# A graph layer with experts on one core: scattering each node's row to its sorted place between the row tiles

**Profiler page.** How to read it: one execution, slowest core, us unless ns; L and a number is a source line. 1 busy time by engine, 2 the same in 40 slices (tenths; PEclk the granted TensorE clock), 3 DMA queues, 4 the chain that set the end, 5 groups by cost and what they waited for, 6 DMA issues and landing times. The chain is left out here.

```text
span 2592.7 us, 34376 instructions
## 1 busy us (share of the span) xinstructions
PE 2014.8 (78%) x8653; PEld 1543.0 (60%) x8704; DVE 1497.8 (58%) x3029; ACT 590.8 (23%) x1505; POOL 1253.2 (48%) x1251
## 2 busy tenths in 40 slices
PE   5996776776676776776777666665999999999995
PEld 4674444454454554554454445554888788888884
DVE  8863777777777878788888757771122112212111
ACT  3642211111111111111111103332222222222221
POOL 6103666666766667777777725773112121211221
PEclk8997878888888888888888887667999999999997
DMA  8423444444444444444444416653332232232224
GB/s 275 173 99 95 124 117 117 116 119 126 131 116 114 122 120 125 130 128 132 124 126 129 125 50 189 194 168 89 68 66 37 66 70 35 37 68 37 66 37 119
DMA packets 159743, 283.78 MB, mean 109 GB/s; under 512 B 29162, under 2 KB 118228, under 8 KB 158868
## 3 DMA queue, kind: packets, MB, share of 16 engines
q0 software_dynamic: 71312, 179.36, 27.5%
q1 hardware_dynamic: 80012, 83.93, 10.3%
q10 hardware_dynamic: 8312, 19.39, 2.1%
HBM read 214.44 MB, written 74.53 MB: 111 GB/s over the span
## 5 line engine op out<-in xcount | busy, mean ns | idle before, releaser
L791 POOL DMA_INDIRECT hbuf<-table,recb x847 | 805.9, 952 | 328.9 <-issue 322.6
L852 PE MATMUL psum<-msg,ident 128*128 128x256 f32 x1840 | 550.9, 460 | 284.4 <-DVE msg L1025 284.4
L852 PEld LDWEIGHTS psum<-msg,ident 128*128 128x128 f32 x1840 | 425.8, 236 | 417.0 <-DVE msg L1025 315.8
L1442 POOL DMA_INDIRECT acc<-yo,id_now x104 | 161.4, 1552 | 637.0 <-DVE yo L1715 609.8
L1505 PE MATMUL psum<-f_xT,fw 128*128 128x256 f32 x1664 | 380.6, 388 | 30.1 <-issue 14.7
L1505 PEld LDWEIGHTS psum<-f_xT,fw 128*128 128x128 f32 x1664 | 323.1, 195 | 80.3 <-issue 19.1
L1014 DVE SCALAR_TENSOR_TENSOR prod<-psum,hd 128x1024 f32<-128x1024 f32 x230 | 281.4, 1224 | 153.9 <-PE psum L843 123.7
L1515 PE MATMUL psum<-fw,hT 128*128 128x256 f32 x1664 | 367.8, 380 | 0.0
L1515 PEld LDWEIGHTS psum<-fw,hT 128*128 128x128 f32 x1664 | 312.8, 190 | 39.6
L1556 ACT ACTIVATE hT<-psum,fb 128x256 f32<-128x256 f32 x416 | 194.9, 473 | 598.9 <-PE psum L1505 538.6
L1017 DVE TENSOR_REDUCE al<-prod 128x32 f32<-128x1024 f32 x230 | 280.6, 1220 | 7.9
(11 more groups left out here) (310 smaller groups left out, 2293.5 us busy)
## 6 DMA issues: line engine op xcount, KB each, us to landing
xr<-xs SPq DMA_DIRECT2D x53, 260.0 KB, 2.7
hbuf<-table,recb POOLq DMA_INDIRECT x847, 2.8
fw<-in_w ACTq DMA_DIRECT2D x12, 1024.0 KB, 7.3
table<-tab SPq DMA_DIRECT2D x49, 136.0 KB, 1.7
recs<-rec ACTq DMA_DIRECT2D x3, 2216.0 KB, 8.1
xnd<-xn SPq DMA_DIRECT2D x49, 128.0 KB, 1.8
xrow<-xnd SPq DMA_DIRECT2D x49, 128.0 KB, 2.2
q2d<-qsq SPq DMA_DIRECT2D x49, 128.0 KB, 1.9
```

Source lines behind the costliest of these rows:

```text
L791: pool.indirect_dma_start(hbuf[:, b, s, :], None, table, bass.IndirectOffsetOnAxis(ap=rec_i[:, b, s, REC // 2 - 1:REC // 2], axis=0)).then ...
L852: mm = pe.matmul(AC[:, 0:C], ident[:], msg[:, k % 2, s, :], start=(k == 0 and s == 0), stop=False, skip_group_check=True)
L1442: pool.indirect_dma_start(acc, bass.IndirectOffsetOnAxis(ap=id_now[:, r:r + 1], axis=0), yo[:, r, :], None, compute_op=ALU.add).then_inc(s ...
```

**Old kernel.**

| what | value |
|---|---|
| median of three runs | 2594.17 us |
| the profiled execution: time, span | 2594.44 us, 2592.7 us |
| mean granted TensorE clock | 0.875 |
| busy PE, PEld | 78%, 60% |
| busy DVE, ACT, POOL | 58%, 23%, 48% |
| gathers of source rows on GpSimd | 847, busy 805.9 us, mean 952 ns |
| GpSimd busy in 800 to 1200 us | 283.48 of 400 us |
| VectorE busy in 800 to 1200 us | 322.43 of 400 us |
| last instruction of GpSimd's gathers starts | 1512.40 us |

**Reference program.**

```python
xn = _layernorm(x)
h = (xn @ W.T).reshape(n, H, D)                      # H = 8, D = 32
h_src, h_dst = h[src], h[dst]
alpha = einsum('ehd,hd->eh', h_src, a_src) + einsum('ehd,hd->eh', h_dst, a_dst)
enc = relu(edge_attr @ edge_W.T + edge_b).reshape(-1, H, D)
alpha = leaky(alpha + sum(enc * h_dst, axis=-1))     # slope 0.2
attn = exp(alpha - amax[dst]) / segment_sum(exp(alpha - amax[dst]), dst)[dst]
out = segment_sum(h_src * attn[..., None], dst)
# a node's own row is h_dst: the same for all edges that end in it
```

**Patch.** Four things. `tab` has four buffers instead of two. Once `place_i` is known, GpSimd scatters each row of `tab` to its sorted place in a new DRAM table `hperm`; rows of tiles 0 to 23, made before the places are known, are loaded back from `table` by SyncE (`own`) and scattered in between, one old tile behind each new one. The edge tiles load own rows from `hperm` by a plain transfer on SyncE instead of GpSimd's indirect one. And GpSimd starts the first eight slots of a tile when the first two groups of tile t - 2 are weighed, and waits for the rest of that tile only before the further groups.

```diff
+TR, OLD, MEET = 4, 24, 39
...
-                tab = sb("tab", [P, 2, ROW], ctx=hs)
+                tab = sb("tab", [P, TR, ROW], ctx=hs)
+                own = sb("own", [P, TR, ROW], ctx=hs)
...
                             sp.wait_ge(xn_ready, t + 1)
                             sp.dma_start(xnd[t * P:t * P + P, :], xn[:, t % 4, :]).then_inc(st_xn[t % 4], 16)
                             sp.wait_ge(tab_ready, t + 1)
-                            sp.dma_start(table[t * P:t * P + P, :], tab[:, t % 2, :]).then_inc(st_tab[t % 2], 16)
-                        for i in range(2):
-                            sp.wait_ge(st_tab[i], 16 * ((NT - 1 - i) // 2 + 1))
+                            sp.dma_start(table[t * P:t * P + P, :], tab[:, t % TR, :]).then_inc(st_tab[t % TR], 16)
+                            r = t - OLD + TR
+                            if 0 <= r < OLD:
+                                sp.wait_ge(st_tab[r % TR], 16 * (r // TR + 1))
+                                after(sp, st_old[r % TR], 16 * (r // TR))
+                                sp.dma_start(own[:, r % TR, :], table[r * P:r * P + P, :]).then_inc(ld_own[r % TR], 16)
+                        for i in range(TR):
+                            sp.wait_ge(st_tab[i], 16 * ((NT - 1 - i) // TR + 1))
                         for i in range(4):
                             sp.wait_ge(st_xn[i], 16 * ((NT - 1 - i) // 4 + 1))
 
...
                                 pool.wait_ge(blk_ready, t // NC + 1)
                             pool.indirect_dma_start(rows[:, t, :], None, blocks,
                                                     bass.IndirectOffsetOnAxis(ap=blki[:, t:t + 1], axis=0)).then_inc(ld_rows[t // NC], 16)
-                        pool.wait_ge(degs_ready, 1)
-                        pool.partition_all_reduce(dmax[:], degs[:], P, bass.bass_isa.ReduceOp.max).then_inc(dmax_ready, 1)
+
+                        def place_rows(t, rows, done):
+                            pool.indirect_dma_start(hperm, bass.IndirectOffsetOnAxis(ap=place_i[:, t:t + 1], axis=0),
+                                                    rows, None).then_inc(done, 16)
+
+                        pool.wait_ge(place_known, 1)
+                        for t in range(OLD, NT):
+                            if t == MEET:
+                                pool.wait_ge(degs_ready, 1)
+                                pool.partition_all_reduce(dmax[:], degs[:], P, bass.bass_isa.ReduceOp.max).then_inc(dmax_ready, 1)
+                            pool.wait_ge(tab_ready, t + 1)
+                            place_rows(t, tab[:, t % TR, :], st_new[t % TR])
+                            r = t - OLD
+                            if r < OLD:
+                                pool.wait_ge(ld_own[r % TR], 16 * (r // TR + 1))
+                                place_rows(r, own[:, r % TR, :], st_old[r % TR])
+                        for i in range(TR):
+                            pool.wait_ge(st_old[i], 16 * ((OLD - 1 - i) // TR + 1))
+                            pool.wait_ge(st_new[i], 16 * ((NT - 1 - OLD - i) // TR + 1))
 
                     @block.tensor
                     def _(pe):
...
                             s = t - 2
                             if 0 <= s < NT:
                                 act.wait_ge(h_mm, s + 1)
-                                after(act, st_tab[s % 2], 16 * (s // 2))
-                                act.copy(tab[:, s % 2, :], HP[s % 2]).then_inc(tab_ready, 1)
+                                after(act, st_tab[s % TR], 16 * (s // TR))
+                                after(act, st_new[s % TR], 16 * ((s - OLD) // TR))
+                                act.copy(tab[:, s % TR, :], HP[s % 2]).then_inc(tab_ready, 1)
                                 act.wait_ge(m_mm, s + 1)
                                 act.copy(xm[:, s, :], MP[s % 2]).then_inc(m_added, 1)
 
...
                         ch.run(v.tensor_copy(place_i[:], pos))
+                        v.sem_inc(place_known, 1)
...
                         def load(t, b):
                             sp.dma_start(xrow[:, b, :], xnd[bass.ds(t * P, P), :]).then_inc(ld_xn[b], 16)
 
+                        def load_own(t, b):
+                            sp.dma_start(hd[:, b, :], hperm[bass.ds(t * P, P), :]).then_inc(ld_hd[b], 16)
+
                         def store(t, b):
                             after(sp, oo_ready, t + 1)
                             sp.dma_start(aggs[bass.ds(t * P, P), :], oo[:, b, :]).then_inc(st_oo[b], 16)
 
                         def tile(t, b):
+                            if not is_last(t):
+                                after(sp, hd_used, t)
+                                load_own(t + 1, 1 - b)
                             if not is_at(t, 0):
                                 store(t - 1, 1 - b)
                             after(sp, q_ready, t + 1)
...
                                 after(sp, g_mm, t)
                                 load(t + 1, 1 - b)
 
+                        load_own(0, 0)
                         load(0, 0)
                         steps(sp, NT, tile)
                         store(NT - 1, (NT - 1) % 2)
...
                     def _(pool):
                         def fetch_tile(t, b):
                             pool.indirect_dma_start(recb[:, b, :], None, recs, bass.IndirectOffsetOnAxis(
-                                ap=stg[:, b, 1:2], axis=0)).then_inc(ld_rec[b], 16)
-                            pool.indirect_dma_start(hd[:, b, :], None, table, bass.IndirectOffsetOnAxis(
-                                ap=stg[:, b, 0:1], axis=0)).then_inc(ld_hd[b], 16)
+                                ap=stg[:, b, :], axis=0)).then_inc(ld_rec[b], 16)
 
                         def gather(b, s):
                             pool.indirect_dma_start(hbuf[:, b, s, :], None, table, bass.IndirectOffsetOnAxis(
...
                         def tile(t, b):
                             n = groups_of(pool, t)
                             lead = pool.value_load(info[0:1, bass.ds(t, 1), 3], min_val=0, max_val=GS - 1)
-                            if not (isinstance(t, int) and t < 2):
-                                gate(pool, msg_ready, groups_before(pool, t - 1), passed)
+                            older = None if isinstance(t, int) and t < 2 else groups_before(pool, t - 2)
+                            if older is not None:
+                                gate(pool, msg_ready, older + 2, passed)
                             gate(pool, ld_rec[b], 8 * (t - b) + 16, passed)
                             for s in range(GS - 1):
                                 with pool.If(lead < s + 1):
...
                                 if not is_at(t, 0):
                                     gate(pool, ld_h[1 - b], rows_upto(pool, t - 1), passed)
                                     gate(pool, rec_turned, 2 * t, passed)
-                                    gate(pool, hd_used, t, passed)
                                 fetch_tile(t + 1, 1 - b)
+                            if older is not None:
+                                gate(pool, msg_ready, groups_before(pool, t - 1), passed)
+
                             def further(k):
                                 with pool.If(n > k):
                                     for s in range(GS * k, GS * k + GS):
...
                                 turned(t + 1, 1 - b)
                             if not (is_last(t) or is_at(t, NT - 2)):
                                 after(act, ld_rec[b], 8 * (t - b) + 16)
-                                after(act, ld_hd[b], 8 * (t - b) + 16)
                                 stage(t + 2, b)
                             after(act, al_ready, t + 1)
                             after(act, g_mm, t - 1)
```

More of the change, by code:

```diff
@@ L152, in gps_kernel @@
     xnd = nc.dram_tensor("xnd", [NP, C], F32).ap()
+    hperm = nc.dram_tensor("hperm", [NP, ROW], F32).ap()
     xs = nc.dram_tensor("xs", [X * XCAP * FT, XW], F32).ap()
@@ L187, in gps_kernel @@
         place_i = sb("place_i", [P, NT], I32)
-        fetch = sb("fetch", [P, NT + 1, 2], I32)
+        fetch = sb("fetch", [P, NT + 1, 1], I32)
         info = sb("info", [P, NT, 6], I32)
@@ L270, in gps_kernel @@
                      "degs_ready", "dmax_ready"), hs)
-                att_cast, att_rest, src_ready, st_rec, st_front = recycled(
-                    ("att_cast", "att_rest", "src_ready", "st_rec", "st_front"), hs)
+                att_cast, att_rest, src_ready, st_rec, st_front, place_known = recycled(
+                    ("att_cast", "att_rest", "src_ready", "st_rec", "st_front", "place_known"), hs)
                 (var_ready, sd_ready, norm_ready, xn_ready, xt_mm, xt_ready, h_mm, m_mm, tab_ready, m_added) = recycled(
@@ L277, in gps_kernel @@
                 ld_x = recycled([f"ld_x{i}" for i in range(NC)], hs)
-                st_tab = recycled([f"st_tab{i}" for i in range(2)], hs)
+                st_tab = recycled([f"st_tab{i}" for i in range(TR)], hs)
```

(8 more changed lines are left out.)

**Predicted.** In the edge tiles VectorE and TensorE, not GpSimd, were taken to set the pace. The terms -7 - 1 - 4 + 5 + 1.7, about -5.3 us, gave 2,589 us, with a range of 2,577 to 2,603 us.

**Outcome.** New time over old: 1.007, so slower.

The kernel after takes 2614.46 us (median of 10 runs, 2611.09 to 2621.01), beside 2594.93 us for the kernel before (10 runs, 2591.83 to 2605.29). The ratio of the means is 1.007, with a 95% interval of 1.0054 to 1.0085: slower by about 18 us (the medians lie 19.5 us apart), and above the 2,603 us at which the forecast range ended.

A forecast was written before the change was run, and what follows sets the result against it.

The forecast's parts named there:

- The hand-over: End of the row tiles: the last scatter must land before the stage ends, a loss of 1.7 us.
- SyncE's wait for a scatter: Row tile 24: SyncE's wait delays a normalised store and the normalisation from 138.04 to near 142; about 5 us lost.
- The ring of four for `tab`: Row tiles: four buffers remove ScalarE waits of 3.21 and 1.9 us for table stores, a gain of about 4 us.
- The large edge tiles: Last three large edge tiles, where GpSimd issues without a gap: one indirect transfer less and earlier gathers gain about 7 us.
- the first tile: First edge tile: one indirect transfer less on GpSimd and earlier gathers give about 1 us.
- GpSimd doesn't set the pace in most edge tiles: Edge tiles: VectorE and TensorE set the pace, so 1.25 us less per tile mostly makes GpSimd idle longer.
- own rows come in time: Edge tiles: the own rows' load lands about 1 us before the product that reads it, so little loss.
- The rival of the forecast: Own rows 0.3 us late at 48 tile boundaries, SyncE's stall 8 us: about 2,606 us; slower by over 0.2% had chance 0.2.

**Why the prediction was wrong.**

The kernel got slower by 0.7%, about 18 us (medians 2614.46 and 2594.93 us), where 2,589 us was forecast. The main cause is what the scatters (GpSimd's indirect stores of each row to its sorted place) do to the end and the middle of the row tiles: the hand-over to the edge tiles grew by 9.9 us and the row tiles by 7.8 us (9.6 us of stall, less 1.8 us won ahead of it), and the edge tiles gave only 4.9 us back. Without the scatters and without SyncE's reloads of the old rows for them, own rows read by the same kind of load in node order, the kernel took 2595.15 us in one execution; with GpSimd also made to arrive late it took 2594.66 us, 0.9986 of the kernel before beside it (0.9972 to 1.0001).

- **The hand-over: the step that failed most.** The forecast gave the end of the row tiles 1.7 us, for the last scatter to land. The hand-over from ScalarE's last copy there to its first instruction of the edge tiles grew by 9.9 us, from 4.3 to 14.1 us. Most of it is one wait: SyncE stood 9.1 us where all engines meet at the stage's end, 0.4 us before. The runs take the 9.9 us apart: 1.2 us for three more rounds of clearing semaphores (the hand-over takes 5.5 us with 11 rounds and GpSimd long done; the kernel after with 8 rounds has 13.0 instead of 14.1 us), 2.2 us because GpSimd is late (7.7 us when it only waits for the last row), 3.4 us that come with scatters made earlier in the stage (11.1 us with the last one 10 us back), and 3.0 us when the last one is issued as the stage ends. Before, GpSimd had ended its part at 183 us, and whatever its end costs was hidden behind 38 us of other engines' work. What GpSimd does in the 3.4 us, and whether the reloads have a part in them, no run shows.
- **SyncE's wait for a scatter.** The mechanism was forecast rightly: SyncE waits at row tile 24, the store of the normalised rows stands behind it, and ScalarE waits for that store. The normalisation started at 140.98 us (forecast near 142). That this first delay came out so near is in part luck: two scatters stood before it and not three, and the store's own 2.3 us to land had no term. The size of the whole was not right: 5 us stood in the sum (4 us, by its own delay from 138.04 to 142), and the stall cost 9.6 us, counted from the moment the sorted places are known to the end of the row tiles (96.0 us, 86.4 us before). With nothing changed but this wait moved four tiles back that stretch took 86.5 us, and the ratio fell from 1.007 to 1.0032. So the scatters' traffic costs this stage nothing that can be seen; the order on SyncE does. Three things were missed. SyncE waited for a scatter not once but 18 times, and behind the first gap of 12.4 us came two of 4.8 and 5.4 us; TensorE stood idle for rows twice, 6.8 us in all (0.7 us before). The scatters were taken at 1.25 us each, but beside VectorE's element-wise operations of 2.66 us they took 2.26 to 3.08 us. And TensorE, idle for want of rows, fell to a granted clock of 0.51 in the next 10 us; with the wait moved it stayed at 1.00.
- **The ring of four for `tab`.** A gain of 4 us was forecast from two waits of 3.21 and 1.9 us. The waits went, but with neither scatters nor reloads the row tiles ended only 1.9 us earlier than before (219.8 for 221.7 us). Two profiles with the same row tiles can differ by that much (221.7 and 223.5 us with two buffers), so the gain is about 2 us and not sharp. A wait of ScalarE was taken for time of the stage: while it waited for the 3.21 us, at 119 to 123 us, TensorE was busy throughout.
- **The large edge tiles.** About 7 us were forecast there and 1 us at the first tile; all the edge tiles together gained 4.9 us in the two profiles, and 2.5 to 7.8 us by all pairs of the eight. The last tile still waits 4.77 us for its gathers (5.47 before). GpSimd issues without a gap from 1457.5 us to the end of them, so there one transfer of 1.25 us less per tile is what it can gain. The early start of eight gathers shows no gain: alone in the kernel before it left the edge tiles at 1332.2 us (1330.1 before) and the waits for gathered rows at 18.3 us (15.8).
- **That GpSimd doesn't set the pace in most edge tiles, and that own rows come in time**, held. 49 transfers of 1.25 us left GpSimd, 61 us, and 4.9 us of them came back. VectorE waited for own rows four times, 4.9 us in all, the longest 1.6 us. The rival of the forecast, late own rows at most boundaries and a stall of 8 us, had the second half right in kind, if too small, and the first wrong.
- **The stages behind** are 3.2 us longer in the profile after (1039.9 for 1036.7 us). In the eight profiles this stretch lies between 1032.4 and 1041.8 us. The two kernels with own rows fetched by GpSimd have 1036.7 and 1032.4 us in it, the six others 1035.6 to 1041.8 us; whether part of it belongs to the change stays open.

On slow scatters beside VectorE, the Trainium skill (SBUF — State Buffer, SBUF: two separate sides) says that GpSimd and VectorE share a port pair as an exclusive lock, which VectorE takes in certain modes, and with two inputs in SBUF against a GpSimd operation that reads SBUF. The trace agrees for the four long VectorE operations: 0.8 us behind the end of each, one of four scatters in a row ended. It doesn't for the operations with two inputs in SBUF on 128x896 floats that follow (7 in 8.52 us): four scatters that began from 148.31 to 152.11 us took 0.96 us each beside them. That the port is the cause, no run here shows.

On the clock, the Trainium skill (TensorE: Matmul & The Clock Gate, Part 1: The HAM clock gate) says that TensorE runs at 1.2 GHz after idling and at 2.4 GHz once busy. The granted clock of 0.51 behind the gap agrees, and 1.00 with the gap taken away.

**What to carry to other kernels.**

Before an engine that ends a stage early is given work up to the stage's end, look at what its end costs: a hand-over between stages is paid by whoever comes last, and here it went from 4.3 to 14.1 us. Don't put a wait for the slow part of a side path (a scatter) in front of a store of the main path on the same in-order queue: ask which buffer stands behind it, and move the wait back by the depth of the ring; here that took the rest of the stage from 96.0 back to 86.5 us. A transfer taken from an engine that isn't the bottleneck gives back only what the bottleneck had waited for it: 4.9 of 61 us here.

**What the runs showed of the hardware that was not expected.**

- An indirect scatter of 128 rows of 1,088 bytes occupies GpSimd 0.96 us, but 2.26 to 3.08 us beside VectorE operations on 128x2401 floats of 2.66 us. Beside the mask operations on 128x1764 floats, of 2.0 us, two took 2.78 and 2.12 us.
- The end of a stage costs more when GpSimd arrives last (2.2 us), and more again when it has issued scatters in it and SyncE reloads for them (3.4 us, with the last scatter 10 us back). The cost sits in the meeting of the engines before the first clearing: 0.4 us with GpSimd long done, then 2.5, 6.4 and 9.1 us.
- One round of clearing a list of semaphores with its barrier costs about 0.4 us (1.1 and 1.2 us for three).
- Behind a wait of 4.58 us in the row tiles TensorE, which had been busy at a granted clock of 1.00, was granted 0.51 over 140 to 150 us and did 20 matmuls there (37 before). The stage lost 9.6 us in all, of which TensorE stood idle 6.8 us.
- Scatters and reloads that nobody waited for cost the row tiles nothing: from the placing to the end they took 86.5 us with all 49 scatters and 24 reloads and 86.5 us with none, though the transfers of 130 to 222 us rose from 95 to 202 GB/s.
